# Local attention in a layered kernel: from head pairs over all tokens to token tiles over all heads

**Profile.** How to read it: one execution, slowest core, us unless ns; L and a number is a source line. 1 busy time by engine, 2 the same in 40 slices (tenths; PEclk the granted TensorE clock), 3 DMA queues, 4 the chain that set the end, 5 groups by cost and what they waited for, 6 DMA issues and landing times. The chain is left out here.

```text
span 2223.8 us, 34232 instructions
## 1 busy us (share of the span) xinstructions
PE 1952.8 (88%) x11540; PEld 1135.8 (51%) x11568; DVE 1485.3 (67%) x2689; ACT 1172.0 (53%) x2385; POOL 570.8 (26%) x491
## 2 busy tenths in 40 slices
PE   6389999996899987999988389999997689999997
PEld 4023323323777755887755123333332467777776
DVE  4688888852656544666544388887881578787787
ACT  3137766774555552555543317666666245545554
POOL 2530000000333320433310221111222035354444
PEclk9569999998899997999999659999999689899999
DMA  1200000001000000000000210000001100000000
GB/s 59 93 30 23 22 26 26 17 1 56 15 6 6 6 0 15 6 6 6 6 0 0 83 44 25 25 25 26 25 4 15 54 1 0 0 0 0 0 0 19
DMA packets 48000, 42.91 MB, mean 19 GB/s; under 512 B 36093, under 2 KB 39549, under 8 KB 44941
## 3 DMA queue, kind: packets, MB, share of 16 engines
q1 hardware_dynamic: 47256, 39.32, 5.3%
q10 hardware_dynamic: 576, 2.16, 0.3%
q0 software_dynamic: 64, 0.07, 0.0%
HBM read 32.79 MB, written 8.39 MB: 19 GB/s over the span
## 5 line engine op out<-in xcount | busy, mean ns | idle before, releaser
L823 DVE TENSOR_REDUCE att_neg_max<-psum 128x1 f32<-128x1024 f32 x512 | 603.4, 1219 | 161.0 <-PE psum L701 156.4
L805 ACT ACTIVATE att_probs<-psum 128x512 f32<-128x512 f32 x1024 | 532.9, 604 | 337.7 <-PE psum L724 337.6
L701 PE MATMUL psum<-att_k_op,att_q_op 72*128 72x512 bf16 x1024 | 339.2, 416 | 61.4 <-PEq L357 51.1
L724 PE MATMUL psum<-att_q_op,att_k_op 74*128 74x512 bf16 x1024 | 325.5, 389 | 19.2 <-ACT att_probs L805 8.2
L1734 ACT ACTIVATE moe_hidden<-psum,moe_b 128x512 f32<-128x512 f32 x256 | 168.8, 689 | 137.3 <-PE psum L74 116.9
L724 PEld LDWEIGHTS psum<-att_q_op,att_k_op 74*128 74x128 bf16 x1024 | 81.9, 97 | 289.2 <-ACT att_probs L805 224.9
L741 PE MATMUL psum<-att_probs,att_v 128*32 128x512 f32 (+2 forms) x1664 | 205.2, 563 | 0.5 <-ACT att_sums L796 0.4
L701 PEld LDWEIGHTS psum<-att_k_op,att_q_op 72*128 72x128 bf16 x1024 | 97.0, 101 | 190.7 <-DVE att_neg_max L823 69.9
L62 DVE CAST moe_hidden_high<-moe_hidden 128x512 fp32r<-128x512 f32 x256 | 148.8, 598 | 42.2 <-ACT moe_hidden L1734 42.2
L911 POOL TENSOR_TENSOR att_diag<-att_probs,att_triangle 128x512 f32<-128x512 f32 x64 | 82.4, 1287 | 320.1 <-ACT att_probs L805 298.6
L1289 ACT ACTIVATE win_p<-win_sm,win_nb,win_q_scale 128x192 f32<-128x192 f32 x256 | 137.6, 539 | 42.6 <-DVE win_nb L1350 41.6
(11 more groups left out here) (226 smaller groups left out, 3176.9 us busy)
## 6 DMA issues: line engine op xcount, KB each, us to landing
att_q_op<-qk_parts SPq DMA_DIRECT2D x48, 192.0 KB
att_k_op<-qk_parts SPq DMA_DIRECT2D x48, 192.0 KB
win_w_pair<-in_win_wj SPq DMA_DIRECT2D x9, 320.0 KB, 2.7
win_table<-in_xpos SPq DMA_DIRECT2D x1, 2048.0 KB, 10.0
moe_w<-in_moe_w SPq DMA_DIRECT2D x2, 1024.0 KB, 5.8
x_ch<-in_x ACTq DMA_DIRECT2D x1, 1024.0 KB, 5.4
qk_parts<-rot_hi SPq DMA_DIRECT2D x4, 256.0 KB, 2.5
qk_parts<-rot_mid SPq DMA_DIRECT2D x4, 256.0 KB, 2.7
```

Of the source, the lines that this page charges most:

```text
L701: last = pe.matmul(buf[:, half * CHUNK:(half + 1) * CHUNK], q_op[r][0:SPLIT_ROWS, j, t * P:(t + 1) * P], k_op[r][0:SPLIT_ROWS, j, half * C ...
L724: mm = pe.matmul(st_bank[(r + e) % 3], k_op[r][:, j, t * P:(t + 1) * P], q_op[r][:, j, half * CHUNK:(half + 1) * CHUNK], start=True, stop= ...
L805: ins = act.activation(probs[:, s % PB, j, :], st_bank[(r + e) % 3], ACT.Exp, scale=scale)
L823: ins = dve.tensor_reduce(neg[:, t, j:j + 1], buf, AX.X, ALU.max, negate=True)
```

**Starting point.**

| | before |
|---|---|
| median of 3 runs | 2221.22 us (2219.67 to 2235.49) |
| span of the profiled execution | 2223.8 us |
| PE busy, whole span | 1952.8 us (88%) |
| DVE busy, whole span | 1485.3 us (67%) |
| ACT busy, whole span | 1172.0 us (53%) |
| POOL busy, whole span | 570.8 us (26%) |
| mask and maximum of 192 keys (L1346, DVE), mean of one | 354 ns |
| exp of 192 keys (L1289, ACT), mean of one | 539 ns |
| turned probabilities to SBUF, 512 columns (L1279, ACT), mean of one | 578 ns |
| sum of the two rotated parts, 512 columns (L1375, POOL), mean of one | 1269 ns |

**Task.**

```python
def _layer(x, wqkv, qs, ksc, wo, lg, lb, w1, b1, w2, b2):
    h = shift_token(x)
    q, k, v = jnp.split(h @ wqkv, 3, axis=-1)      # each 512 wide, then to 8 heads
...
    q = l2norm(q) * qs
    k = l2norm(k) * ksc
    q, k = rotary_xpos(q, k)
    o = local_attention(q, k, v)                   # each block of 64 queries sees its own and the block before
...
    x = x + o @ wo
    h = shift_token(x)
...                                                # layer norm
    a, g = jnp.split(h @ w1 + b1, 2, axis=-1)
    x = x + (a * jax.nn.gelu(g, approximate=False)) @ w2 + b2
    return x

# in local_attention: q is times 8, bt the token's place, btk that of the key
sim = jnp.einsum('bhwid,bhwjd->bhwij', bq, bk)
mask = (i < j) | (i > j + WINDOW) | (j == -1)
attn = jax.nn.softmax(jnp.where(mask, -jnp.finfo(sim.dtype).max, sim), axis=-1)
out = jnp.einsum('bhwij,bhwjd->bhwid', attn, bv)
```

**Patch.** The four programs and the output projection become one program per layer, which goes over 16 tiles of 128 tokens with all 8 heads. In 24 slots each engine runs the stages of different tiles, in a fixed order. q, k and v are projected token-major as 128 x 512; q and k are rotated by VectorE from PSUM with the halves exchanged by address, their squares reduced along the free axis, and they are scaled and then turned to channel-major. A unit is four heads of a tile: eight products of 64 queries by 128 keys over a band that a bf16 matmul wrote into the bank, then maximum and difference on VectorE, exp, turn, and values with a 65th column of ones that gives the sum. The values of the neighbouring half tile are brought to the other partitions by DMA. The output is divided, turned, projected and added per tile. q_bank, k_bank, the score, turn and output banks are single; q and v share one, k and the output another. The layer's loop is unrolled. The layer's weights are loaded at its start. Not shown here: ScalarE's squares, roots, exps and copies from PSUM (take_q, take_k, take_v, take_p, take_o), GpSimd's sum of the rotated parts and scaling by the inverse norm, the splits of h and of the weights, the tables.

```diff
-        with nc.Fori(0, DEPTH) as l:
-            layer_start(nc, s, A, l)
-            with nc.Fori(0, PAIRS) as j:
-                head_pair(nc, k, s, A, l, j)
-            output_projection(nc, k, s, l)
-            with rearmed(nc, *(f"ln5_{n}" for n in LN_SEMS)) as own:
-                layer_norm(nc, k, "ln5", s.h, s.h, lambda b: s.cols[:, LN_G:LN_G + 1],
-                           lambda b: s.cols[:, LN_B:LN_B + 1], names=lambda nc, *names: own)
-            geglu(nc, k, s)
+                dve.tensor_copy(s.band[:, :, :], s.band32[:, :, :])
+        for l in range(DEPTH):
+            window_layer(nc, k, s, A, l)
+            with nc.sbuf_tensor(f"win_h{l}", [P, TOK], F32) as s.h:
+                ffn_start(nc, s, l)
+                with rearmed(nc, *(f"ln5{l}_{n}" for n in LN_SEMS)) as own:
+                    layer_norm(nc, k, f"ln5{l}", s.h, s.h, lambda b: s.cols[:, LN_G:LN_G + 1],
+                               lambda b: s.cols[:, LN_B:LN_B + 1], names=lambda nc, *names: own)
+                geglu(nc, k, s, l)
...
+    LAG_V, LAG_T, LAG_S, LAG_O, LAG_Y = 4, 5, 6, 7, 8
+    SLOTS = TILES + LAG_Y
+    UNITS_W = 2 * TILES
+    Q_RING, V_RING, K_RING = 6, 4, 3
...
+        s_banks = k.psum[:, 0:2, 0:2 * KEYS].rearrange("p e (j n) -> p e j n", j=2)
+        p_bank = k.psum[:, 2, :].rearrange("p (j e n) -> p j e n", j=2, e=2)
+        o_bank = k.psum[:, 3, 0:QUAD * V_COLS].rearrange("p (j e n) -> p j e n", j=2, e=2)
+        q_bank, k_bank, qv_bank, ko_bank = (k.psum[:, i, :] for i in (4, 5, 6, 7))
...
+        @block.tensor
+        def _(pe):
+            def project(i, which, bank):
+                a = tok(i)
+                pe.matmul(bank, s.h_high[:, a], s.w_high[:, which, :], start=True, stop=False)
+                pe.matmul(bank, s.h_high[:, a], s.w_low[:, which, :], start=False, stop=False)
+                return pe.matmul(bank, s.h_low[:, a], s.w_high[:, which, :], start=False, stop=True)
+            def project_q(i):
+                pe.wait_ge(h_low_done, 2 * (i // 4 + 1))
+                if i:
+                    pe.wait_ge(q_rotated, 3 * i)
+                project(i, 0, q_bank).then_inc(q_ready, 1)
+            def project_k(i):
+                if i:
+                    pe.wait_ge(k_rotated, 3 * i)
+                project(i, 1, k_bank).then_inc(k_ready, 1)
+            def project_v(i):
+                if i:
+                    pe.wait_ge(q_taken, i)
+                project(i, 2, qv_bank).then_inc(v_ready, 1)
+            def turn_q(i):
+                pe.wait_ge(q_scaled, i + 1)
+                pe.wait_ge(v_taken, i + 1)
+                for j in range(PAIRS):
+                    last = pe.transpose(qv_bank[:, j * P:(j + 1) * P], qk[:, i % Q_RING, 0, j * P:(j + 1) * P],
+                                        k.ident[:, :])
+                last.then_inc(q_turned, 1)
+            def turn_k(i):
+                pe.wait_ge(k_scaled, i + 1)
+                if i >= 3:
+                    pe.wait_ge(y_added, i - 2)
+                elif i:
+                    pe.wait_ge(k_passed, i)
+                for j in range(PAIRS):
+                    last = pe.transpose(ko_bank[:, j * P:(j + 1) * P], qk[:, i % Q_RING, 1, j * P:(j + 1) * P],
+                                        k.ident[:, :])
+                last.then_inc(k_turned, 1)
+            def score(u):
+                i, g = u // 2, u % 2
+                if g == 0:
+                    pe.wait_ge(q_taken, i + 1)
+                    pe.wait_ge(k_passed, i + 1)
+                    if i:
+                        pe.wait_ge(k_passed, i)
+                if u:
+                    pe.wait_ge(less_done, u)
+                for e in range(2):
+                    pe.matmul(k.psum[:, e, 0:2 * KEYS], k.ident_bf[:, :], s.band[:, int(i % SEQ_TILES == 0), :],
+                              start=True, stop=False, skip_group_check=True)
+                for j in range(2):
+                    for e, w in ((0, 0), (1, 1), (0, 1), (1, 0)):
+                        rows, at = slice(e * W_DIM, (e + 1) * W_DIM), slice(w * WINDOW, (w + 1) * WINDOW)
+                        last = pe.matmul(s_banks[at, e, j, :], q_ch[rows, i % 2, 2 * g + j, at],
+                                         k_ch[rows, i % K_RING, 2 * g + j, w * WINDOW:w * WINDOW + KEYS],
+                                         start=False, stop=True, skip_group_check=True)
+                last.then_inc(scored, 1)
+            def turn_p(u):
+                pe.wait_ge(exp_done, u + 1)
+                if u:
+                    pe.wait_ge(p_taken, u)
+                for j in range(2):
+                    for e in range(2):
+                        last = pe.transpose(p_bank[:, j, e, :], pr[:, u % 2, e, j, :], k.ident[:, :])
+                last.then_inc(p_turned, 1)
+            def values(u):
+                i, g = u // 2, u % 2
+                pe.wait_ge(p_taken, u + 1)
+                pe.wait_ge(v_shifted[i % V_RING], shifts(i))
+                if u:
+                    pe.wait_ge(normed, u)
+                for j in range(2):
+                    for e in range(2):
+                        for w, source in ((0, vs), (1, v)):
+                            at = slice(w * WINDOW, (w + 1) * WINDOW)
+                            last = pe.matmul(o_bank[at, j, e, :], pt[:, u % 2, j, e, at],
+                                             source[:, i % V_RING, 4 * g + 2 * j + e, :], start=True, stop=True,
+                                             skip_group_check=True)
+                last.then_inc(valued, 1)
+            def turn_o(i):
+                pe.wait_ge(normed, 2 * i + 2)
+                if i + 2 < TILES:
+                    pe.wait_ge(k_passed, i + 3)
+                elif i:
+                    pe.wait_ge(y_added, i)
+                for j in range(PAIRS):
+                    last = pe.transpose(ko_bank[:, j * P:(j + 1) * P],
+                                        o_tok[:, i % 2, 2 * j:2 * j + 2, :].rearrange("p h d -> p (h d)"),
+                                        k.ident[:, :])
+                last.then_inc(o_turned, 1)
+            def project_o(i):
+                pe.wait_ge(o_taken, i + 1)
+                for j in range(PAIRS):
+                    last = pe.matmul(ko_bank[:, 0:P], s.wo[:, j, :], o_ch[:, i % 2, j, :],
+                                     start=j == 0, stop=j == PAIRS - 1)
+                last.then_inc(projected, 1)
+            pe.wait_ge(w_low_done, 1)
+            pe.wait_ge(s.weights_loaded, 16 * LAYER_WEIGHTS * (l + 1))
+            for n in range(SLOTS):
+                if LAG_Y <= n:
+                    project_o(n - LAG_Y)
+                if LAG_T <= n < TILES + LAG_T:
+                    turn_q(n - LAG_T)
+                    turn_k(n - LAG_T)
+                if LAG_S <= n < TILES + LAG_S:
+                    score(2 * (n - LAG_S) + 1)
+                if n < TILES:
+                    project_q(n)
+                if LAG_S <= n < TILES + LAG_S:
+                    turn_p(2 * (n - LAG_S))
+                if n < TILES:
+                    project_k(n)
+                if LAG_O <= n < TILES + LAG_O:
+                    values(2 * (n - LAG_O) + 1)
+                if LAG_T <= n < TILES + LAG_T:
+                    score(2 * (n - LAG_T))
+                if LAG_V <= n < TILES + LAG_V:
+                    project_v(n - LAG_V)
+                if LAG_S <= n < TILES + LAG_S:
+                    turn_p(2 * (n - LAG_S) + 1)
+                    values(2 * (n - LAG_S))
+                if LAG_O <= n < TILES + LAG_O:
+                    turn_o(n - LAG_O)
...
+            def rotate(i, which, bank, squared, added, turned, done):
+                t, src = i % SEQ_TILES, heads(bank)
+                dve.wait_ge(squared, i + 1)
+                if i == 0:
+                    dve.wait_ge(folded, 2 * which + 2)
+                if i >= Q_RING:
+                    dve.wait_ge(turned, i - Q_RING + 1)
+                dve.tensor_tensor(heads(qk[:, i % Q_RING, which, :]), src,
+                                  table[:, 2 * which, t, :].unsqueeze(1).broadcast_to([P, W_HEADS, W_DIM]),
+                                  ALU.mult).then_inc(done, 1)
+                if i:
+                    dve.wait_ge(added, i)
+                h = W_DIM // 2
+                for a, b in ((0, h), (h, 0)):
+                    dve.tensor_tensor(heads(part[:, which, :])[:, :, a:a + h], src[:, :, b:b + h],
+                                      table[:, 2 * which + 1, t, a:a + h].unsqueeze(1).broadcast_to([P, W_HEADS, h]),
+                                      ALU.mult).then_inc(done, 1)
+            def reduce(i, which, squared, done):
+                dve.wait_ge(squared, i + 1)
+                dve.tensor_reduce(stat[:, i, which, :], heads(sq[:, which, :]), AX.X, ALU.add).then_inc(done, 1)
...
+            def less_max(u):
+                dve.wait_ge(scored, u + 1)
```

(220 more changed lines are left out.)

378 lines of the change are left out of this document (96 added, 282 removed).

**Forecast.** TensorE's throughput was taken to bound the kernel before, a loop through single banks the new one. Tiles 208 us, filling and draining 12, start 11, feed-forward 42: 273 a layer, 106 less in all, 2115 us, 8 in 10 between 2045 and 2190.

**Outcome.** Run time went down by 5.4%.

The kernel after takes 2107.59 us (median of 4 runs, 2098.82 to 2109.57) beside 2227.98 us for the kernel before (2219.67 to 2235.49). The ratio is 0.9458, 95% interval 0.9423 to 0.9492: 120 us less.

A forecast was written before the change was run, and what follows sets the result against it.

The forecast's parts named there:

- The main cause: Head pairs of the kernel before: TensorE, busy 58.25 of 62 us in each, bounds the stage by its throughput.
- The new bound: Tile loop after: single banks, add_y, turn_k, odd score (2.4 us together) and VectorE's 8.8 form about 12 us with waits.
- The size of a tile: Each of sixteen tiles in the new attention loop: 13 us, with TensorE put at 12 and VectorE at 8.8.
- The feed-forward: End of each layer: 58 us less 16 for the output projection, leaving 42 us.
- The start: Beginning of each layer, weights landing and split: 11 us.
- The sum: One whole layer: 231 us plus 42 for the feed-forward, 273 us, 53 less than before.
- The way to the other side: Tile loop: single banks make engines take turns, 17 us a tile, kernel 2243 us; chance of slower by over 1%: 0.08.

**Why the prediction came out near, and which of its steps were off.**

**The main cause, confirmed.** Before, TensorE bounded the two halves of each head pair, but for the ends of the second, and the change takes 88 us of its busy time out of the attention part of a layer (248.1 to 160.1 us), by dropping the projections of the turned copies, the norm sums and the spreading of inverses, and by making score and value products 64 wide. The prediction said so, and the runs show it: with the turned copies in the kernel before projected by one matmul instead of three, 29 us of TensorE's work, that kernel took 30.3 us less; with one score product of each tile issued twice it took 33.7 us more, its tile going from 1.87 to 2.20 us; and with 4.1 us of TensorE work a tile put back into the kernel after, which is 109 of the 173 us that both layers had lost, 76 of the 120 us gained were lost again (91 of 127 within the layers of the profiles). One program in place of four, with their barriers, can't be the main cause: TensorE was busy 235.5 of the pairs' 251.5 us, barriers included, so a layer had 16 us of that kind at most. How the rest of the gain divides between fewer barriers and fewer passes on the other engines, no run separates.

**The new bound, foreseen in kind.** The prediction named a loop of add_y, turn_k, the odd score and VectorE's work. That ring sets the slot, one turn of the loop over the tiles: moving ScalarE's copy of the turned output ahead of an exp, with no work changed, took the slot from 10.92 to 9.86 us and the kernel to 2072.03 us, 35.6 us less (30.8 of it in the layers), while 0.69 us more TensorE work a tile away from the ring left the middle slots at 10.91 us. The prediction had missed a stretch of the ring: from VectorE's difference through the exp, the copy behind it and the output projection, 2.4 us to the start of add_y. It had put all of VectorE's work, 8.8 us, into the ring instead; from the maxima to the end of that difference it is 6.6 us. The two errors nearly cancel.

**The size of a tile, too high.** It took 13 us; measured are 10.92. TensorE was priced at 12 us and is busy 9.14. The prediction divided a group's busy time by its count, 0.44 us for one matmul of a split projection. But three such groups take turns, their instructions overlap one another, and in the kernel before, too, the start of one lies 0.23 us behind the start of the last at a granted clock of 1.00. The Trainium skill, page "Perfetto Trace Analysis", section "Identifying the Most-Contended Engine", says that matmul busy share is not a good measure of how close TensorE is to its roofline, since its instructions are pipelined. The price of one is no better read from busy time in this trace: 0.44 us by it against 0.23 by distance. A half-width instruction was priced at 0.081 us, and the 64-wide score and value products take 0.038. VectorE was priced at 8.8 us a tile and is busy 7.79: a 512-column pass takes 0.69 us, not 0.73, which makes 0.3 of it, and passes overlap a little. So the 24 slots took 197.0 us where 220 were forecast, although three of them lasted 12.3 to 12.8 us.

**The clock, not in the sum.** Those three slots, and three of layer 1, are ones in which TensorE's granted clock fell from 1.00 to 0.50 for about 3 us, right on the turns and the odd score that the ring waits for. They cost 10 us together. With the copy moved ahead of the exp no middle slot had this, and with 0.69 us more TensorE work a tile one had, in place of six.

**The feed-forward, too low.** It was put at 42 us, 58 less 16 for the output projection, a figure with no row behind it, and takes 57.0. The window that was read, 821 to 879 us, did not begin where the output projection did: that ran from 811.66 to 825.00, 13.3 us, and all but 4 of them lay in front. The stage itself was 54.4 us before; it is 2.6 us longer now, 0.9 of it for a pass that splits w1, which now stands between the loop and the first matmul. The start was forecast at 11 us and takes 7.7.

**The sum.** 273 us a layer were forecast, 261.7 and 263.1 measured. In layer 0 the terms were off by -23, +15 and -3 us, and the first two partly cancelled. Together the two layers came out 21 us below the forecast: in the profiles they lost 127 us where 106 were forecast. That 2115 us is so close to 2107.59 owes something to the terms that cancelled, and something to luck: the stages outside the change took 9 us more than before in this profile, and the median of the kernel before rose from 2221.22 us, on which the forecast was built, to 2227.98. The way to the other side, 17 us a tile by engines taking turns at single banks, did not come: VectorE is idle for 2.9 us in a slot of 10.92. How much of that is due to the single banks and how much to the fixed order of the work, no run here separates.

**What to carry to other kernels.**

Read an engine's price from the distance between the starts of successive instructions, and lay windows on the first and last instruction of a stage, not on round times. When a change takes work off the bounding engine, look for the ring that closes next, and walk it through every engine that only copies: here one copy standing behind an exp cost 1.06 us a slot. To find how much room an engine has, put a known amount of work on it away from the ring, and a larger one: in a middle slot 0.69 us cost nothing, 4.14 cost 3.03, so the room was 1.1 us. And compare the changed stages alone as well as whole times: a run with more work on TensorE came out 11 us faster, 6.6 of them in stages that it did not touch.

**What the runs showed of the hardware.**

A half of a 64 x 64 fp32 product with 128 columns takes 0.038 us (16 instructions in 0.60 us). A full-width instruction of 192 columns takes 0.16 us, as 0.33 us for two in the kernel before show, which by columns is 0.11 us for 128. The products in quarters of the array thus go nearly three times as fast, and in either order tried. The Trainium skill, page "TensorEngine Tiling (Array Packing)", section "Overview", has 64 x 64 as four independent tiles, and for a small dimension of up to 64 a speedup of up to 2 times. With both the contracted and the output dimension at 64, the measured rate of nearly three lies below 2 times 2, an estimate from that page; no run here shows the tiles at work at the same time.

TensorE's granted clock was 0.60 in the first five slots (568.1 to 593.0 us), after 10.2 us in which it had nothing to do and with a wait of 5.7 us after the first tile's projections. There a 512-column projection starts 0.43 us behind the last, the level of 1.2 GHz, where it is 0.23 us in the middle slots at a clock of 1.00, the level of 2.4 GHz. The filling of the loop is paid partly at the lower level.

The clock also fell in the middle of the loop. In six slots of the kernel after, the granted clock was near 0.50 for about 3 us, right after a wait of TensorE, and such a slot took 12.3 to 12.9 us in place of 10.92. It fell after all four waits of 2.26 us and after two of the fourteen of 1.74. With 0.69 us more TensorE work a tile it fell after one of four waits of 1.57 us and after none of 1.05; where the waits were 0.69 us, with a copy moved ahead or with 4.14 us more TensorE work, it did not fall in the middle of the loop at all. So work added to an engine that waits can cost less than nothing: with the 0.69 us more the two layers took 4.5 us less. No run changes the waits and nothing else.
